# Six pairs with row products, and the moved rows added in the stored output by accumulating transfers

## The edit

Six pairs instead of five are computed with products. The 15 moved units are no longer added to the slot by GpSimd. The slot is stored without them, and GpSimd waits for the store of these rows and then starts a transfer that adds `moved` to the stored output. ScalarE waits for the end of such a transfer before it writes its half of `moved` again, and SyncE waits for the last two at the end.

```diff
--- before.py
+++ after.py
@@ -27,7 +27,7 @@
 
 
 
-WINOGRAD = (3, 6, 9, 12, 14)
+WINOGRAD = (2, 4, 7, 9, 12, 14)
 
 LOW, HIGH, ALL = slice(0, 64), slice(64, 128), slice(0, 128)
 
@@ -121,6 +121,10 @@
 
     def moves_before(u):
         return sum(by_scalar(*AWAY[v]) for v in range(u))
+
+    def summed_by(m):
+
+        return 16 * (m // 2 + 1)
 
     def aways_before(u):
 
@@ -221,7 +225,7 @@
         home_done = sem("home_done")
         away_done = sem("away_done")
         move_done = sem("move_done")
-        add_done = sem("add_done")
+        summed = [sem(f"summed{n}") for n in range(2)]
 
         def at(t, a, b):
             return t[:, a * W:b * W]
@@ -266,9 +270,7 @@
 
             def wait_away(k, i):
                 u = away_before(k) + i
-                if by_scalar(k, i):
-                    sp.wait_ge(add_done, moves_before(u + 1))
-                else:
+                if not by_scalar(k, i):
                     sp.wait_ge(away_done, 2 * aways_before(u + 1))
 
             def paced_store(k, n, a, b):
@@ -325,6 +327,8 @@
                     sp.wait_ge(stored[k % XRING][n], landed(k))
 
             sp.wait_ge(stored[LAST % XRING][4], 16)
+            for m in range(moves_before(len(AWAY)) - 2, moves_before(len(AWAY))):
+                sp.wait_ge(summed[m % 2], summed_by(m))
 
         @block.gpsimd
         def _(pool):
@@ -341,18 +345,23 @@
                                         at(halves[:, k % HRING, 0, :], a, b), ALU.subtract).then_inc(lo_ready, 1)
 
             def add_away(k, i):
+
                 u = away_before(k) + i
                 m = moves_before(u)
                 pool.wait_ge(move_done, 2 * (m + 1))
-                slot = xbuf[:, k % XRING, :]
                 if k in WINOGRAD:
+                    pool.wait_ge(stored[k % XRING][1], landed(k))
                     first = away_units(k)[i][0][0]
                     rows = sum(n for _, n in away_units(k)[i])
-                    away, part = at(slot, first, first + rows), moved[:, m % 2, 0:rows * W]
+                    there = [out[2 * k + b, :, first:first + rows, :].rearrange("c h w -> c (h w)") for b in range(2)]
+                    part = moved[:, m % 2, 0:rows * W]
                 else:
-                    away = at(slot, 28 * i, 28 * i + 28).rearrange("p (n m) -> p n m", m=2 * BN)[:, :, BN:]
+                    for n in (2, 3):
+                        pool.wait_ge(stored[k % XRING][n], landed(k))
+                    there = [out[2 * k + b, :, 28:56, :].rearrange("c (n h) w -> c n (h w)", n=2)[:, :, BN:] for b in range(2)]
                     part = moved[:, m % 2, 0:2 * BN].rearrange("p (n m) -> p n m", m=BN)
-                nc.gpsimd.tensor_tensor(away, away, part, ALU.add).then_inc(add_done, 1)
+                pair = bass.AP(there[0].tensor, there[0].offset, [[there[1].offset - there[0].offset, 2]] + list(there[0].ap))
+                nc.gpsimd.dma_start(pair, part, accum_op=ALU.add).then_inc(summed[m % 2], 16)
 
             def make_lines(k):
                 s = k % XRING
@@ -392,15 +401,12 @@
 
             for k in range(NP):
 
-                if k >= 2 and k - 2 not in WINOGRAD and k != WINOGRAD[0]:
-                    add_away(k - 2, 1)
                 for c in range(len(chunks(k))):
                     if (k, c) == (LAST, 1):
                         add_away(k - 1, 0)
                     if (k, c) != (0, 0):
                         lo(k, c)
-                if k >= 2 and k - 2 not in WINOGRAD and k == WINOGRAD[0]:
-
+                if k >= 2 and k - 2 not in WINOGRAD:
                     add_away(k - 2, 1)
                 if k == 0:
                     weights_of_products()
@@ -442,7 +448,7 @@
                 bank = 4 + 2 * (u % 2)
                 act.wait_ge(away_conv, away_blocks_before(k, i + 1))
                 if m >= 2:
-                    act.wait_ge(add_done, m - 1)
+                    act.wait_ge(summed[m % 2], summed_by(m - 2))
                 unit = away_units(k)[i]
                 size = unit[0][1] * W
                 for here, there in ((LOW, HIGH), (HIGH, LOW)):
```

## The computation

```python
def _L0_conv_ref(x, W):
    cw = jnp.clip(W, -1.0, 1.0)
    bw = cw + jax.lax.stop_gradient(jnp.sign(W) - cw)
    return jax.lax.conv_general_dilated(x, bw, window_strides=(1, 1), padding=((1, 1), (1, 1)),
                                        dimension_numbers=('NCHW', 'OIHW', 'NCHW'))
def _gn(v, G=32, eps=1e-05):
    B_, C_, H_, W_ = v.shape
    g = v.reshape(B_, G, C_ // G, H_, W_)
    m = jnp.mean(g, axis=(2, 3, 4), keepdims=True)
    s = jnp.var(g, axis=(2, 3, 4), keepdims=True)
    return ((g - m) / jnp.sqrt(s + eps)).reshape(v.shape)
return x + _L0_conv_ref(_gn(x), L0_conv_W)
```

## Baseline

| what | before |
|---|---|
| time, median of 2 runs | 200.21 us |
| time of the profiled execution | 200.65 us |
| its span | 198.8 us |
| TensorE busy | 190.9 us, 96% |
| VectorE busy | 164.5 us, 83% |
| ScalarE busy | 149.7 us, 75% |
| GpSimd busy | 166.7 us, 84% |
| input and output transfers | 51.54 MB, 73.7% of 16 DMA engines' span |
| granted TensorE clock | full in all of the 40 slices |

### One profiled run, no edit

The page is one execution under the profiler, slowest core; times in us unless marked ns, Lnnn a source line. Parts: engine busy times, 40 slices in busy tenths (PEclk is TensorE's granted clock), DMA queues, the critical chain, the costliest instruction groups (busy, mean ns, idle before and its releaser), DMA issues.

```text
span 198.8 us, 10035 instructions
## 1 busy us (share of the span) xinstructions
PE 190.9 (96%) x4482; PEld 168.4 (85%) x4482; DVE 164.5 (83%) x355; ACT 149.7 (75%) x142; POOL 166.7 (84%) x85
## 2 busy tenths in 40 slices
PE   1999999999999999999999999999999999999993
PEld 0588888879859988988999988899998999889992
DVE  2799999996999997689999778998877899816764
ACT  3176999799999179899909989981998999598000
POOL 1019886999999999999999997999999799999800
PEclk9999999999999999999999999999999999999999
DMA  6978887861788878868878788797888884826554
GB/s 210 376 242 265 306 276 241 298 224 43 305 262 322 283 294 270 297 253 288 303 261 329 244 317 295 262 321 256 311 256 311 278 293 170 331 85 240 223 195 162
DMA packets 18698, 52.17 MB, mean 262 GB/s; under 512 B 2080, under 2 KB 5024, under 8 KB 18656
## 3 DMA queue, kind: packets, MB, share of 16 engines
q1 hardware_dynamic: 18656, 51.54, 73.7%
HBM read 25.84 MB, written 25.69 MB: 259 GB/s over the span
## 4 chain that ended last, share of the span: by engine, by line
PE 68%; ACT 14%; DVE 11%; DMA 3%; issue 1%; SPq 0%; DVEq 0%; ACTq 0%
PE psum L752 68%; ACT halves L436 5%; DVE stats L512 5%; ACT xnorm L430 4%; DMA xbuf<-in_x_dram 3%; ACT moved L449 3%; DVE xbuf L583 1%; DVE xbuf L569 1%; DVE own L520 1%; ACT line_halves L459 1%; ACT std L425 1%; ACT lines_norm L463 1%; DVE xbuf L593 1%; DVE halves L551 1%; DVE dev L531 0%
## 5 line engine op out<-in xcount | busy, mean ns | idle before, releaser
L752 PE MATMUL psum<-halves,w_taps 64*64 64x385 f16 (+8 forms) x4140 | 183.2, 325 | 0.1
L752 PEld LDWEIGHTS psum<-halves,w_taps 64*64 64x64 f16 x4140 | 156.6, 107 | 18.8 <-ACT moved L449 0.8
L340 POOL TENSOR_TENSOR halves<-xnorm,halves 128x784 f16<-128x784 f32 (+5 forms) x35 | 91.7, 2639 | 19.5 <-ACT xnorm L430 19.2
L512 DVE BATCH_NORM_STATS2 stats<-xbuf 128x6 f32<-128x448 f32 x112 | 60.7, 611 | 4.1 <-DMA xbuf<-in_x_dram 3.9
L436 ACT ACTIVATE halves<-xbuf,coef 128x784 f16<-128x784 f32 (+5 forms) x35 | 50.7, 1449 | 2.4 <-DVE coef L535 1.8
L430 ACT ACTIVATE xnorm<-xbuf,coef 128x784 f32<-128x784 f32 (+5 forms) x35 | 50.5, 1443 | 0.0
L449 ACT ACTIVATE moved<-psum 64x784 f32<-64x784 f32 (+1 forms) x30 | 25.5, 849 | 8.3 <-PE psum L752 7.7
L355 POOL TENSOR_TENSOR xbuf<-xbuf,moved 128x784 f32<-128x784 f32 (+1 forms) x15 | 29.3, 1953 | 0.8 <-ACT moved L449 0.8
L583 DVE SCALAR_TENSOR_TENSOR xbuf<-psum,xbuf 64x784 f32<-64x784 f32 (+1 forms) x30 | 26.2, 875 | 0.9
L569 DVE SCALAR_TENSOR_TENSOR xbuf<-psum,xbuf 128x784 f32<-128x784 f32 x20 | 19.3, 966 | 4.8 <-PE psum L752 4.8
L381 POOL TENSOR_TENSOR line_halves<-lines_norm,line_halves 128x1512 f16<-128x1512 f32 (+1 forms) x10 | 20.9, 2112 | 0.5 <-ACT lines_norm L463 0.5
(11 more groups left out here) (36 smaller groups left out, 72.0 us busy)
## 6 DMA issues: line engine op xcount, KB each, us to landing
xbuf<-in_x_dram SPq DMA_DIRECT2D x48, 448.0 KB, 4.6
out_dram<-xbuf SPq DMA_DIRECT2D x43, 392.0 KB, 3.9
xbuf<-in_x_dram SPq DMA_DIRECT2D x16, 224.0 KB, 4.2
out_dram<-xbuf SPq DMA_DIRECT2D x5, 504.0 KB, 3.5
out_dram<-xbuf SPq DMA_DIRECT2D x5, 448.0 KB, 3.2
out_dram<-xbuf SPq DMA_DIRECT2D x5, 364.0 KB, 3.7
out_dram<-xbuf SPq DMA_DIRECT2D x5, 252.0 KB, 4.7
out_dram<-xbuf SPq DMA_DIRECT2D x1, 224.0 KB, 2.0
```

The source lines that it names most:

```text
L340: nc.gpsimd.tensor_tensor(at(halves[:, k % HRING, 1, :], a, b), at(xnorm[:, k % NRING, :], a, b), at(halves[:, k % HRING, 0, :], a, b), AL ...
L512: nc.vector.bn_stats(stats[:, n, :], xbuf[:, s, n * STAT:(n + 1) * STAT]).then_inc(blocks_ready, 1)
L752: mm = pe.matmul(outs[:, :, left:right], weights, ins[:, :, left + dx:right + dx], start=first_step, stop=last_step)
```

## Measured

Slower: a run takes 20.1% more time than it did.

| what | before | after |
|---|---|---|
| time, median | 200.2 us (10 runs) | 245.33 us (11 runs, 238.97 to 249.17) |
| ratio | | 1.2006, 95% interval 1.1958 to 1.2055 |
| time of the profiled execution | 200.65 us | 246.97 us |
| its span | 198.8 us | 245.1 us |
| TensorE busy | 190.9 us | 202.4 us |

The change makes the kernel a fifth slower. The ratio compares 240 us with 200 us, since it leaves out the executions more than 1.5% above the fastest; the profile shown here is of one of those left out, and its spans are a few microseconds longer for that. By the medians the difference is 45.1 us.

A forecast was written before the change was run, and what follows sets the result against it. The prediction took TensorE to bound the kernel, busy 190.9 of 198.8 us. It summed 200.2 - 1.3 (three away rows fewer) + 22.5 (five stalls before lo) = 221.4 us and predicted 221 us, range 205 to 236.

The forecast's parts named there:

- the five pieces of `lo` that the forecast named: In pairs with products, k = 2, 4, 7, 9, 12: lo(k+2) comes late and stalls TensorE, 4.5 us a time.
- the one named: In GpSimd's order, adding unit (k, 0) before lo(k+2) waits until the store of rows 0 to 15 has landed.
- only this term: GpSimd's wait for the store in front of lo(k+2) stalls TensorE five times, adding 22.5 us.
- transfers would catch up once TensorE stalls: At the stalls before lo(k+2): the store may be issued 2 to 4 us earlier against the pair; 4.5 us taken each.
- the sixth pair: On TensorE, one more pair with products cuts three away rows, saving 1.3 us.
- GpSimd's additions: On GpSimd, 29.3 us of additions go, but they are off the path.
- The way to the other side: Relieved GpSimd keeps lo(k+2) ahead of TensorE, only the 1.3 us remain, 199 us; within 2% got 0.07.

## Afterwards

### Why the prediction was right in its direction and wrong in its size

The kernel took 245.33 us; forecast were 221 us, with a range of 205 to 236.

- **The main cause, and it was foreseen: GpSimd works in order, and its new wait for a store stands in front of work that TensorE needs.** That work is `lo`, the lower half of a pair, which GpSimd forms and TensorE multiplies. With the waits kept and the accumulating transfers replaced by a tiny addition the kernel took 228.87 us, against 201.96 us with neither waits nor transfers: 26.9 us for the wait alone (21.3 us by the fastest execution of each). In the kernel after, TensorE stopped before exactly the five pieces of `lo` that the forecast named; the fifth stop came from an earlier wait in GpSimd's order, not from the one named. The Trainium skill, "DMA: Bandwidth & Descriptors", section "Anatomy of one DMA", says that DMA engines do not wait on semaphores and that any such wait happens on the issuing sequencer before dispatch. The trace agrees: GpSimd idled for 5.19 us from 59.01 us on, until a store had landed at 63.65 us; then it issued the accumulation, and `lo` came behind it.
- **The step that failed: the sum had only this term. It put the cost of the 15 accumulating transfers at nothing, without a reason.** With all of them kept but aimed at rows stored long before, so that hardly anything waits, the kernel took 218.33 us: 16.4 us above the 201.96 us. Without this term the kernel would have been inside the range, as the 228.87 us show. The page before had the warning: 73.7% of the DMA engines' span was in use. The new queue took 42.4 us of the engines' time in the kernel after, beside 147.3 us of the other; in a span of 200 us the two would have filled 95% of it.
- **The same traffic made the stalls longer than forecast.** The forecast took a store's landing time, 4.1 us, from the kernel before, said that transfers would catch up once TensorE stalls, and came to 4.5 us for a stall, 22.5 us for five. The 448 KB stores that GpSimd waits for landed in a median of 3.2 us before, 4.5 us with the wait alone and 6.1 us in the kernel after. The five stalls were 28.0 us there, 5.6 us each.
- **That the wait alone came near the forecast's 22.5 us is in part luck.** In its profile (an execution of 222.41 us) TensorE stopped four times in front of `lo`, for 14.5 us in all, less than was forecast. A further 6.0 us are longer busy time of TensorE (195.6 against 189.6 us), which the forecast did not have.
- **Why 6.37 MB weigh so much.** As plain writes they took 16.0 us of the DMA engines and the kernel 205.08 us; as accumulations 39.4 us and 218.33 us. The Trainium skill, "DMA: Bandwidth & Descriptors", section "Rules for kernel authors", says that an accumulate reads its destination and writes it later, with nothing holding the bytes in between, so that one must wait for the earlier transfer's semaphore. That is why the wait can't just be dropped. The 2.5 times longer occupation is this case's own measurement; no run here separates the reading back from the smaller packets (some 1.9 against 4.3 KB on average).
- **The two costs roughly add up.** By the medians they are 26.9 + 16.4 = 43.3 us, and the changed kernel stands 43.4 us above the 201.96 us. By the fastest execution of each kernel they are 21.3 + 15.2 = 36.5 us, of 37.8 us. The wait-alone run has only four executions, from 222 to 230 us, so the close agreement of the medians may be chance; the sum is good to some microseconds, not to tenths.
- **A term left out: the clock.** The same multiplications kept TensorE busy 189.6 us with neither waits nor transfers and 202.4 us in the kernel after, at a mean granted clock of 0.929. Of the 44.9 us between the two spans, 200.2 and 245.1 us, 12.8 us are this longer busy time, and 32.1 us are idle time (42.7 less 10.6). Windows of 1 us, with TensorE's busy time in each times what the granted clock lacked of full, add up to an estimate of 10.8 us for the clock. The rest is not the clock: in the kernel with plain writes TensorE was busy for 193.3 us at a granted clock of 1.00. The forecast had counted the holes, but not that the clock falls in them and stays low for some microseconds of work after them. The Trainium skill, "TensorE: Matmul & The Clock Gate", Part 1, says that the gate is released by activity and has two levels only. The windows agree, their means being mixtures of the two: TensorE nearly idle at a mean of 0.83, then fully busy at a mean of 0.60, and back at 1.00.
- **A term with the wrong sign: the sixth pair.** The forecast took 1.3 us off. TensorE's busy time did fall, by 1.1 us, but the kernel before with the new list of pairs and nothing else took 203.45 us against 200.42 (ratio 1.0143, 1.0099 to 1.0188). GpSimd was busier (173.7 us), and 2.0 us of waits of TensorE for `lo` are new. That is not all of it: with the new list and no additions on GpSimd at all (147.8 us busy) the kernel was still 1.5 us slower than before. What costs the rest is open.
- **GpSimd's additions were nearly off the path,** as the forecast said: with the sixth pair and no additions at all it took 201.96 us, 1.5 us less than with them. There was little to win for the price. The way to the other side, that the store would land early enough because GpSimd is relieved of 29.3 us, did not come: in front of its 15 issues GpSimd stood idle for 56.8 us.
- Issuing the accumulation later, behind the next `lo`, brought the full kernel from 245.33 to 226.66 us (fastest executions 238.97 and 225.00). It did not cure it: TensorE's wait for `lo` fell from 28.8 to 5.6 us, while 11.3 us of waits for `line_halves`, the inputs of the products, came in, since the wait then stood in front of those.

### What to carry to other kernels

Before work moves from an engine to an accumulating transfer, count two things: how full the DMA engines already are, with the transfer taken at about two and a half times its bytes, and what stands behind its wait in the issuing engine's order. A wait on an engine with slack costs nothing only if the next piece of work has more slack than the wait is long; putting the issue later helps only if nothing urgent stands behind the new place either. And a stall of TensorE is dearer than its length, since the clock stays low after it; here 32.1 us of added idle time came with another 12.8 us of busy time for the same work, some 10.8 us of it by the clock.

### What was not expected of the hardware

The accumulating transfers took 2.5 times the DMA time of plain writes of the same bytes from the same queue (39.4 against 16.0 us for 6.37 MB), in 2.2 times the packets (3,312 against 1,488), and landed in a median of 6.0 us (448 KB) and 7.5 us (392 KB), where stores of 392 KB took 4.0 us. The smaller transfers, in two pieces of rows per image, were the slower ones.

GpSimd's own additions took longer while such transfers were under way. First a row of the page of the kernel with neither waits nor transfers, then the same of the kernel after:

```profile
L387 POOL TENSOR_TENSOR line_halves<-lines_norm,line_halves 128x1512 f16<-128x1512 f32 (+1 forms) x12 | 25.0, 2108 | 0.2
```

```profile
L390 POOL TENSOR_TENSOR line_halves<-lines_norm,line_halves 128x1512 f16<-128x1512 f32 (+1 forms) x12 | 27.7, 2553 | 0.0
```

The mean of one was 2,108 to 2,117 ns in the four kernels with six pairs and no accumulating transfers, the plain writes included, but 2,553 to 2,584 ns in the three with them. The 35 pieces of `lo` took 89.8 to 90.0 us without accumulations and 92.3 to 95.1 us with them. The profile's spans on GpSimd are rough, and why they grow is not shown; but the longer `lo` stands in the same path as the wait.

Execution times spread more than before, 238.97 to 249.17 us against 199.82 to 201.12. The granted clock was 0.935 to 0.948 in the executions up to 242 us and 0.921 to 0.929 in those above 246 us. Which of the two led the other is not shown.
